# Register loads and copies of running sums moved from VectorE to ScalarE in a graph attention kernel

## The edit

The loads of tile numbers (`js`) and columns (`ks`), and the copies of `tot` to `acc1`, are done by ScalarE. ScalarE does the loads right after the two exponentials of the batch and then releases the slot records (`places_read`); it does the copies after `hidden`, once VectorE has signalled the second scan (`summed`), with a drain after each copy as before. `last_col` gets one buffer per batch buffer. VectorE's drain behind the second half's scan is left out.

```diff
--- before.py
+++ after.py
@@ -1600,7 +1600,7 @@
                     of_tile = [sb(f"of_tile_{tag}{v}", [NTP, SLOTS], fp32, ph) for v in range(2)]
                     same = sb(f"same_tile_{tag}", [1, GPB, GS], fp32, ph)
                     in_tile = sb(f"slots_in_tile_{tag}", [1, GPB], fp32, ph)
-                    last_col = sb(f"last_column_{tag}", [1, GPB], i32, ph)
+                    last_col = [sb(f"last_column_{tag}{b}", [1, GPB], i32, ph) for b in range(NB)]
                     z = sb(f"z_{tag}", [P, H, SLOTS], fp32, ph)
                     zc = sb(f"zc_{tag}", [P, H, SLOTS + 1], fp32, ph)
                     lift = sb(f"lift_{tag}", [P, H, SLOTS + 1], fp32, ph)
@@ -1622,7 +1622,7 @@
                     oh_ok, own_ok = sem(f"tile_one_hot_{tag}"), sem(f"own_part_{tag}")
                     args, weighed, faded = (sem(f"arguments_ready_{tag}"), sem(f"weights_ready_{tag}"),
                                            sem(f"shrink_factors_ready_{tag}"))
-                    kept = sem(f"sums_kept_{tag}")
+                    places_read, summed = sem(f"places_read_{tag}"), sem(f"sums_ready_{tag}")
                     gate_s, gate_p, gate_v = sem(f"gate_sync_{tag}"), sem(f"gate_pool_{tag}"), sem(f"gate_vector_{tag}")
                     gate_a = sem(f"gate_act_{tag}")
                     if counting:
@@ -1691,7 +1691,7 @@
                                 sp.wait_ge(gathered[b], (i + 1) * 16 * SLOTS)
                                 sp.sem_inc(gate_s, 1)
                                 fetch_rows(i + 1, b)
-                                sp.wait_ge(kept, i * NB + b + 1)
+                                sp.wait_ge(places_read, i * NB + b + 1)
                                 sp.sem_inc(gate_s, 1)
                                 fetch_records(i + 1, b)
                         for b in range(NB):
@@ -1803,11 +1803,27 @@
                             act.dma_start(he_d[first_edge(i, b), :].rearrange("(p c) w -> p c w", p=P),
                                           he[b % 2][:, 0:CHUNKS[b], :]).then_inc(he_out[b % 2], 16)
 
+                        def places(b):
+                            js = [act.value_load(fl[b][0:1, GS * u, R_J:R_J + 1], min_val=0, max_val=NT)
+                                  for u in range(GPB)]
+                            ks = [act.value_load(last_col[b][0:1, u:u + 1], min_val=1, max_val=GS) for u in range(GPB)]
+                            A.drain().then_inc(places_read, 1)
+                            return js, ks
+
+                        def keep(k, b, js, ks):
+                            act.wait_ge(summed, k + 1)
+                            for u in range(GPB):
+                                A.activation(flat(acc1[:, ds(js[u], 1), :]),
+                                             tot[b][:, :, ds(ks[u] + GS * u, 1)].rearrange("p a c -> p (a c)"), ACT.Copy)
+                                A.drain()
+
                         def turn(i, early):
                             for b in range(NB):
                                 exps(i * NB + b)
+                                js, ks = places(b)
                                 if early:
                                     hidden(i, b)
+                                keep(i * NB + b, b, js, ks)
 
                         for b in range(NB):
                             act.sem_inc(he_out[b], 16)
@@ -1841,7 +1857,7 @@
                             V.tensor_reduce(in_tile[:, :], same[:, :, :], AX.X, ALU.add)
                             V.scalar_tensor_tensor(z[:, :, :], z[:, :, :], 0.2, z[:, :, :], ALU.mult, ALU.max)
                             dve.drain()
-                            V.tensor_copy(last_col[:, :], in_tile[:, :])
+                            V.tensor_copy(last_col[b][:, :], in_tile[:, :])
                             V.tensor_scalar(zc[:, :, 1:SLOTS + 1], z[:, :, :], LOW, None, ALU.max)
                             dve.drain()
                             V.tensor_tensor_scan(flat(run_max[:, :, :]), flat(lift[:, :, :]), flat(zc[:, :, :]), 0.0,
@@ -1872,19 +1888,11 @@
                                     dve.wait_ge(faded, i * NB + b + 1)
                                     dve.sem_inc(gate_v, 1)
                                 dve.drain()
-                                V.tensor_tensor_scan(flat(tot[b % 2][:, rows, :]), flat(shrink[:, rows, :]), flat(prod[:, :, :]),
-                                                     0.0, ALU.mult, ALU.add)
-                                if f:
-                                    ks = [dve.value_load(last_col[0:1, u:u + 1], min_val=1, max_val=GS) for u in range(GPB)]
-                                else:
-                                    js = [dve.value_load(fl[b][0:1, GS * u, R_J:R_J + 1], min_val=0, max_val=NT)
-                                          for u in range(GPB)]
-                                dve.drain()
-                            for u in range(GPB):
-                                V.tensor_copy(flat(acc1[:, ds(js[u], 1), :]),
-                                              tot[b % 2][:, :, ds(ks[u] + GS * u, 1)].rearrange("p a c -> p (a c)"))
-                                last = V.drain()
-                            last.then_inc(kept, 1)
+                                last = V.tensor_tensor_scan(flat(tot[b % 2][:, rows, :]), flat(shrink[:, rows, :]),
+                                                            flat(prod[:, :, :]), 0.0, ALU.mult, ALU.add)
+                                if not f:
+                                    dve.drain()
+                            last.then_inc(summed, 1)
 
                         def turn(i, early):
                             for b in range(NB):
```

## What the kernel has to compute

```python
def _gat_layer(h, src, dst, Ws, Wd, a_s, a_d, bias):
    N = h.shape[0]
    xs = (h @ Ws).reshape(N, H, C)
    xd = (h @ Wd).reshape(N, H, C)
    alpha_s = jnp.sum(xs * a_s, axis=-1)
    alpha_d = jnp.sum(xd * a_d, axis=-1)
    e = alpha_s[src] + alpha_d[dst]
    e = jax.nn.leaky_relu(e, NEG_SLOPE)
    emax = jax.ops.segment_max(e, dst, num_segments=N)
    ex = jnp.exp(e - emax[dst])
    denom = jax.ops.segment_sum(ex, dst, num_segments=N)
    alpha = ex / (denom[dst] + EPS)
    msg = xs[src] * alpha[:, :, None]
    out = jax.ops.segment_sum(msg, dst, num_segments=N)
    return out.reshape(N, H * C) + bias
...
src = edge_index[0]
dst = edge_index[1]
h = x
for i in range(L):
    h = _gat_layer(h, src, dst, Ws[i], Wd[i], att_s[i], att_d[i], b[i])
    if i < L - 1:
        h = jax.nn.relu(h)
return h
```

## Baseline

| what | value |
|---|---|
| timed runs, median of 3 | 8349.4 us (8338.25 to 8350.93) |
| span of the profiled execution | 9669.7 us |
| GpSimd busy | 5950.5 us, 62% of that span |
| VectorE busy | 5012.0 us, 52% |
| TensorE matmul busy | 4418.9 us, 46% |
| ScalarE busy | 1673.1 us, 17% |
| two copies per batch to `acc1` (line 1884), stretch 3150 to 4400 us | 91 of 276 ns median |

### Its profile

How to read it: one execution, slowest core, us unless ns; L and a number is a source line. 1 busy time by engine, 2 the same in 40 slices (tenths; PEclk the granted TensorE clock), 3 DMA queues, 4 the chain that set the end, 5 groups by cost and what they waited for, 6 DMA issues and landing times. The chain is left out here.

```text
span 9669.7 us, 82770 instructions
## 1 busy us (share of the span) xinstructions
PE 4418.9 (46%) x14438; PEld 2755.6 (28%) x14438; DVE 5012.0 (52%) x11188; ACT 1673.1 (17%) x3458; POOL 5950.5 (62%) x5435
## 2 busy tenths in 40 slices
PE   6277787633333322222322222566656665554442
PEld 5133333322222311211221111233333333343332
DVE  6277777755555444544444444444444444554443
ACT  1322222221111211111211111211111111110002
POOL 2477777456655455655455555455556556888886
PEclk8688988755555555555655555778778777765555
DMA  2433333443332233333333332444444453344444
GB/s 61 135 61 62 63 63 62 46 131 85 85 83 82 75 82 85 87 88 84 76 88 84 83 88 77 118 124 128 130 124 132 130 126 34 36 36 36 36 36 86
DMA packets 673822, 804.66 MB, mean 83 GB/s; under 512 B 312241, under 2 KB 513273, under 8 KB 672600
## 3 DMA queue, kind: packets, MB, share of 16 engines
q0 software_dynamic: 317520, 531.92, 27.2%
q1 hardware_dynamic: 313896, 114.11, 4.7%
q10 hardware_dynamic: 42336, 157.90, 4.6%
HBM read 578.06 MB, written 225.40 MB: 83 GB/s over the span
## 5 line engine op out<-in xcount | busy, mean ns | idle before, releaser
L1719 POOL DMA_INDIRECT big<-table_layer,slot_rows_L x2400 | 2303.8, 960 | 1720.2 <-issue 1198.7
L2452 POOL DMA_INDIRECT sums_by_source<-big,to x800 | 1264.3, 1580 | 280.7 <-issue 210.7
L1738 PE MATMUL own_ps_L<-of_tile_L,big 50*128 50x16 f32 x1224 | 283.2, 369 | 2363.3 <-DVE fade_L L1853 1318.3
L987 POOL DMA_INDIRECT big<-table_layer,idx_L x912 | 1094.2, 1200 | 354.9 <-issue 296.2
L2051 PE MATMUL ps<-big,w 128*128 128x512 f32 x1792 | 926.7, 666 | 347.5 <-ACT big L2072 276.1
L2020 POOL DMA_INDIRECT big<-table_layer,rec_m x904 | 870.3, 963 | 275.4 <-issue 266.3
L2112 DVE SCALAR_TENSOR_TENSOR big<-ps,nbb,big 128x128 f32 x1792 | 545.8, 346 | 948.0 <-remote 652.9
L1738 PEld LDWEIGHTS own_ps_L<-of_tile_L,big 50*128 50x128 f32 x1224 | 271.7, 324 | 2437.7 <-issue 2429.0
L1079 PE MATMUL sums_L<-h,ident 128*128 128x512 f32 x1344 | 720.0, 686 | 414.3 <-issue 218.6
L1730 PE MATMUL psH_L<-w,h 128*128 128x256 f32 x1584 | 680.4, 610 | 439.0 <-ACT big L1800 336.6
L1875 DVE TENSOR_TENSOR_SCAN big<-h,products_L 128x1122 f32<-128x1122 f32 x300 | 747.5, 2492 | 27.5 <-issue 4.6
(11 more groups left out here) (445 smaller groups left out, 7207.0 us busy)
## 6 DMA issues: line engine op xcount, KB each, us to landing
hidden_edge_parts<-big ACTq DMA_DIRECT2D x72, 768.0 KB
hidden_edge_parts<-big ACTq DMA_DIRECT2D x72, 640.0 KB
big<-table_layer,slot_rows_L POOLq DMA_INDIRECT x2400
h<-in_edges ACTq DMA_DIRECT2D x75, 384.0 KB
h<-in_edges ACTq DMA_DIRECT2D x75, 320.0 KB
table_layer<-xr SPq DMA_DIRECT2D x49, 298.0 KB
big<-table_layer,idx_L POOLq DMA_INDIRECT x912
big<-table_layer,rec_m POOLq DMA_INDIRECT x904
```

What stands on the lines that cost most here:

```text
L987: G.indirect_dma_start(out=g[b][:, u, s, :], out_offset=None, in_=table, in_offset=bass.IndirectOffsetOnAxis(ap=at, axis=0)).then_inc(gath ...
L1719: G.indirect_dma_start(out=ring[b][:, s, :], out_offset=None, in_=tab1_d[l], in_offset=bass.IndirectOffsetOnAxis(ap=at_rows[b][:, s, R_POS ...
L1738: last = PE.matmul(own_ps[:, c * SLOTS:(c + 1) * SLOTS], own1T[:, c * P:(c + 1) * P], of_tile[b % 2][:, :], start=True, stop=True)
L2452: G.indirect_dma_start(out=sum_d[s], out_offset=bass.IndirectOffsetOnAxis(ap=to[u][:, s:s + 1], axis=0), in_=msg[u][:, s, :], in_offset=No ...
```

## Forecast, written ahead of the run

The prediction took GpSimd and VectorE to pace the middle attention layers. Most of VectorE's 450 us saving was to fall into slack; 60 us less of GpSimd's waits gave 8290 us, range 8080 to 8365.

## Measured

Run time stayed within half a per cent, up by 0.26%.

The changed kernel took 8363.7 us (median of 11 runs, 8357.95 to 8385.63) against 8344.3 us of the kernel before (11 runs): ratio 1.0026, 95% interval 1.0018 to 1.0033. It is slower by about 20 us, a quarter of a per cent.

What follows compares the result with a forecast made beforehand.

Steps and rivals of the forecast that it cites:

- GpSimd paces the layers: Middle attention layers: GpSimd issues sixteen gathers per batch, one every 1.25 us, about 20 us per batch.
- most of VectorE's shorter chain falls into slack: VectorE's batches: about 3 us each saved, 450 us over 150, mostly slack as clean ones last 16 us against GpSimd's 20.
- VectorE paces the layers beside GpSimd: Middle attention layers: two engines set the pace; GpSimd waited 111 us of the profiled stretch for VectorE's products.
- An eighth of GpSimd's waits for VectorE's products and for slot rows: Three attention layers: earlier records and slot rows shorten waits of some 500 us; an eighth, 60 us, is gained.
- the stretch that the prediction read: Profiled part of the middle attention layers: 731 GpSimd gathers taking 694 us, with GpSimd idle 538 us.
- its second wait: GpSimd's wait for slot rows in the profiled stretch of the middle attention layers, 59 us.
- The way to a slower end: ScalarE holds the next exponentials behind loads and copies, 1 us in 25 of 150 batches: 25 us more; slower 0.17.

## Review

### Why the prediction was wrong

The main cause of the 20 us: in the first attention layer, VectorE makes a pair of bf16 compares in each of 48 batches, to count the source nodes, and a GpSimd gather that starts while the first of them runs is held up. With the copies gone from VectorE the compares start at a moment that hits a gather in every one of the 48 batches, by 0.9 to 1 us in most of them. GpSimd paces the layer, so it grew from 1046.9 to 1075.1 us: gathers took 42 us more than their usual 0.945 us each, against 17 us before. With the compares pushed back by one added fp32 addition of 0.37 us and all else of the change kept, that fell to 10 us, the layer to 1044.4 us and the kernel to 0.9997 of the kernel before (0.9988 to 1.0006).

Point by point:

- **GpSimd paces the layers, a batch lasts about 20 us, and most of VectorE's shorter chain falls into slack: right.** The gathers stand 1.25 us apart in all layers. VectorE was to be freed of about 3 us a batch; its wait for gathers grew by 3.5 us a batch, from 598 to 1120 us over 150 batches. That VectorE paces the layers beside GpSimd, as the prediction had it too, was not so in a profile near the timed length: there GpSimd waited 19 us for it in all three layers.
- **An eighth of GpSimd's waits for VectorE's products and for slot rows, 60 of some 500 us, would be given back: wrong, and the step that failed.** The waits were read from a profile 16% longer than the timed runs. This is GpSimd's idle time over all three layers there (us, and the number of waits):

```profile
  DVE products_L L1866: 361.6, 35
  DMA slot_rows_L<-slot_records: 159.8, 3
```

The waits for slot rows do not come back from batch to batch. Two of the three, 58.6 and 81.0 us, stand ahead of the first gather of the second and the third layer, and one of 20.2 us early in the first; the stretch that the prediction read holds only the 58.6 us, so its second wait was one event. The waits for products are of the stretched profile: in a profile of the same kernel that spans 8337.8 us, GpSimd waited 19 us for VectorE's products in all three layers and 138 us for slot rows; in the changed kernel 19 and 143 us. There was nothing to give back; scaling a wait that only a stretched profile shows did not make it a wait of the timed runs.
- **The way to a slower end, ScalarE late with the next exponentials because of its new loads and copies, 8375 us: the time was near by luck, the mechanism was not there.** In the changed kernel ScalarE still waits for the arguments that VectorE makes for its exponentials, 8.5 us in a batch of the second layer, after its copies. With all of ScalarE's loads and copies in place and the compares pushed back, the loss was gone. And the kernel before, with nothing on ScalarE and an fp32 addition of 0.60 us put ahead of the compares, became slower: 1.0015 (1.0005 to 1.0024). It is luck, too, that 8363.7 us lies just inside the predicted 8080 to 8365 us: no term of the sum stood for what happened.
- **What was left out.** The sum held VectorE's instructions for harmless wherever VectorE has slack. It looked at no batch of the first layer, where VectorE's compares can hold GpSimd, and took VectorE's earlier start for a gain or nothing. The other part of the change, the earlier release of the slot records, plays no role in the loss: with it put back behind the copies the kernel took 8367.6 us, 1.0032 of the kernel before (1.0018 to 1.0046).

Which gather is hit, read from five profiles near the timed length (all but that of the kernel before with the added addition), 48 pairs of compares each: every gather that started 0.09 to 0.87 us after the first compare ended 0.88 to 0.90 us after the start of the second one, which follows the first by 1.25 to 1.28 us, whenever the gather itself had begun. Gathers that started 1.2 us after the first compare or later lost nothing, and of those that started within 0.04 us of it most did not either. As gathers come every 1.25 us, a pair cost up to 1.2 us or nothing. The kernel before had 20 of 48 pairs at the free place (compares about 1.24 us after a gather's start, 0.00 to 0.02 us ahead of the next); the changed kernel had 38 of 48 between 0.93 and 1.04 us after one, close to the dearest place.

The Trainium skill, page "SBUF — State Buffer", section "Who interferes with whom", says: "A DVE instruction with two SBUF inputs contends with a GpSimd instruction that reads SBUF" (DVE is VectorE), and that the order of issue decides which of them is blocked. The trace agrees that they contend and that the order matters: both compares and the added fp32 additions read two operands in SBUF, the gather reads its row numbers there, and a gather took 1.92 us when it started 0.22 us behind a compare but 0.94 us when it started 0.01 us behind one. It shows VectorE hardly held by the gather, though: that compare took 1.40 us instead of 1.36. And a held gather ran on beside the second compare of the pair, which reads two operands in SBUF too: it ended 0.28 us after that compare, less than its usual 0.94. That the reading of row numbers is the part of the gather that waits was not tried.

What stays open: the first layer's 26 to 28 us are more than the 19 us between the medians. From the first gather of the first layer to the last of the third, the kernel before took 3213 us and the changed kernel 3247 and 3237 in its two profiles, 24 to 34 us more; the rest of the kernel, which the change leaves as it was, took between 5123 and 5137 us in the six profiles near the timed length, so single profiles settle the sum no better than that.

### What to carry to other kernels

Taking work off an engine that has slack gained nothing here, but it moved the start of everything behind it. Look for instructions there that can hold up the engine that does set the pace, and where they fall against its steps. Choose that place on purpose: here one added instruction of 0.37 us was worth 28 us of a layer. And where a profile's span is far from the timed runs, take instruction durations and order from it, and no waits, not even scaled down. Before a wait is multiplied by the number of batches, count how often it occurs: three waits in three layers are not a cost per batch.

### What the runs showed of the hardware that was not expected

- A bf16 compare of 2176 columns (1.33 us) delays a GpSimd gather by up to 1.2 us or not at all, and a shift of a few hundredths of a microsecond decides it: with the compares of the changed kernel pushed back by an added fp32 addition of 230 columns, gathers that started 0.01 to 0.03 us after a compare took mostly 0.94 us, but four of them took 2.12 to 2.13.
- An fp32 addition of 420 columns with two operands in SBUF, added to the kernel before, did the same to a gather that started 0.13 us after it: 1.28 us instead of 0.94.
- VectorE's 2.49 us scan and its 1.06 us fp32 products, which take one operand from PSUM, ran beside the gathers of the second and third layers, and of the 1600 gathers there in the changed kernel only one, the third layer's first with 5.0 us, took more than 1.1 us.
- The same kernel gave profiles of 9669.7 and 8337.8 us. In the longer one VectorE stood idle for up to 7.1 us ahead of a copy to `acc1` (0.5 in the shorter), with nothing on record that ended it, and ScalarE for up to 42 us ahead of its copy in `hidden` (7.5), 2719 us ahead of all 144 of them (816); what made it longer isn't known.
